# A fused decoder layer on one core: the software-pipelined loop over sequences gets another order of work on every engine

## The diff under test

Every engine's list of pieces in the loop is put into another order. On TensorE the products `xat_values`, whose stationary operand has 32 columns, stood alone, with other work between any two of them; now two follow each other four times for each sequence. The step also begins at another point of the cycle, so `pipeline` has one more step ahead (in which nothing is there to do), the load and split of a sequence are one step later, and the code ahead of the loop is gone. Two waits are new: `xat_max` on `q_pT` (a slot of `Px` that was transposed) and `mla_latents_take` on `p_s` (the last scores that read `KT`). No operation is added or taken away, and phase B is as it was. The lists of ScalarE, VectorE and GpSimd change in the same way as that of TensorE; of VectorE's the beginning is shown, of the others only what is spoken of.

```diff
@@ pipeline(), every engine @@
         def pipeline(eng, step):
 
-            for j in range(-1, LOOP_FROM):
+            for j in range(-2, LOOP_FROM):
                 step(j)
             with eng.Fori(LOOP_FROM, B - 2) as j:
@@ SyncE @@
...
-    if there(j + 2): load_xT(j + 2)
+    if there(j + 1): load_xT(j + 1)
...
-            load_xT(0)
             pipeline(sp, step)
...
@@ TensorE @@
-    if there(j - 3): xat_probs_T(j - 3, 4)
-    if there(j): mla_latents_T(j)
-    if there(j - 1): mla_values(j - 1, 1)
-    if there(j - 2): xat_keys_T(j - 2)
                 for e in early_expert(j, 0): expert(0, e)
-    if there(j - 3): xat_scores(j - 3, 7)
-    if there(j - 3): xat_probs_T(j - 3, 5)
-    if there(j): mla_query(j, 0)
-    if there(j - 1): mla_probs_T(j - 1, 2)
-    if there(j - 3): xat_values(j - 3, 3)
-    if there(j - 2): xat_queries_T(j - 2, 0)
-    if there(j - 3): xat_values(j - 3, 4)
-    if there(j - 1): mla_out_T(j - 1, 1)
-    if there(j - 3): xat_probs_T(j - 3, 6)
+    if there(j - 2): xat_queries_T(j - 2, 1)
     if there(j): mla_query_T(j, 0)
-    if there(j - 1): mla_probs_T(j - 1, 3)
-    if there(j - 1): mla_values(j - 1, 2)
-    if there(j): mla_scores(j, 0)
-    if there(j - 2): xat_scores(j - 2, 0)
-    if there(j - 3): xat_values(j - 3, 5)
-    if there(j - 1): mla_out_T(j - 1, 2)
-    if there(j): mla_query(j, 1)
-    if there(j - 2): xat_queries_T(j - 2, 1)
     if there(j - 1): mla_values(j - 1, 3)
     if there(j - 2): xat_scores(j - 2, 1)
+    if there(j): mla_query(j, 1)
     if there(j - 3): xat_probs_T(j - 3, 7)
+    if there(j): mla_scores(j, 0)
     if there(j - 3): xat_values(j - 3, 6)
+    if there(j - 3): xat_values(j - 3, 7)
+    if there(j - 2): xat_scores(j - 2, 2)
     if there(j - 1): mla_out_T(j - 1, 3)
+    if there(j - 2): xat_probs_T(j - 2, 0)
+    if there(j - 3): xat_unfold(j - 3)
+    if there(j): mla_query_T(j, 1)
+    if there(j - 2): xat_scores(j - 2, 3)
+    if there(j - 1): mla_project(j - 1)
+    if there(j - 3): xat_out_T(j - 3)
+    if there(j): mla_query(j, 2)
     if there(j): mla_probs_T(j, 0)
-    if there(j): mla_query_T(j, 1)
-    if there(j - 2): xat_scores(j - 2, 2)
-    if there(j - 3): xat_values(j - 3, 7)
-    if there(j - 1): mla_project(j - 1)
-    if there(j - 2): xat_probs_T(j - 2, 0)
+    if there(j): mla_scores(j, 1)
                 if phase_b_begins(j): prepare_T(0)
-    if there(j - 2): xat_scores(j - 2, 3)
-    if there(j - 3): xat_unfold(j - 3)
-    if there(j): mla_query(j, 2)
+    if there(j - 2): xat_probs_T(j - 2, 1)
     if there(j): mla_values(j, 0)
-    if there(j): mla_scores(j, 1)
+    if there(j): mla_query_T(j, 2)
+    if there(j - 2): xat_probs_T(j - 2, 2)
                 if phase_b_begins(j): route(0)
-    if there(j - 3): xat_out_T(j - 3)
-    if there(j - 2): xat_probs_T(j - 2, 1)
+    if there(j - 3): xat_project(j - 3)
+    if there(j): mla_out_T(j, 0)
     if there(j - 2): xat_scores(j - 2, 4)
-    if there(j): mla_out_T(j, 0)
-    if there(j): mla_query_T(j, 2)
+    if there(j): mla_query(j, 3)
+    if there(j - 1): xat_x_T(j - 1)
+    if there(j + 1): mla_latents(j + 1)
+    if there(j): mla_probs_T(j, 1)
+    if there(j - 2): xat_scores(j - 2, 5)
+    if there(j): mla_scores(j, 2)
+                for e in early_expert(j, 1): expert(0, e)
     if there(j - 2): xat_values(j - 2, 0)
-    if there(j + 1): mla_latents(j + 1)
-    if there(j - 3): xat_project(j - 3)
-                for e in early_expert(j, 1): expert(0, e)
-    if there(j): mla_query(j, 3)
-    if there(j - 2): xat_scores(j - 2, 5)
-    if there(j - 1): xat_x_T(j - 1)
-    if there(j - 2): xat_probs_T(j - 2, 2)
     if there(j - 2): xat_values(j - 2, 1)
-                for e in early_expert(j, 2): expert(0, e)
-    if there(j): mla_scores(j, 2)
     if there(j - 1): xat_qkv(j - 1)
     if there(j - 2): xat_probs_T(j - 2, 3)
-    if there(j): mla_probs_T(j, 1)
-                for e in early_expert(j, 3): expert(0, e)
     if there(j): mla_query_T(j, 3)
     if there(j - 2): xat_scores(j - 2, 6)
+    if there(j): mla_values(j, 1)
+    if there(j - 2): xat_probs_T(j - 2, 4)
+    if there(j): mla_scores(j, 3)
+    if there(j + 1): mla_latents_T(j + 1)
+    if there(j - 1): xat_keys_T(j - 1)
+    if there(j): mla_out_T(j, 1)
+                for e in early_expert(j, 2): expert(0, e)
     if there(j - 2): xat_values(j - 2, 2)
-    if there(j): mla_scores(j, 3)
+    if there(j - 2): xat_values(j - 2, 3)
+    if there(j - 2): xat_scores(j - 2, 7)
+    if there(j): mla_probs_T(j, 2)
+    if there(j - 2): xat_probs_T(j - 2, 5)
+    if there(j + 1): mla_query(j + 1, 0)
+    if there(j): mla_values(j, 2)
+    if there(j - 2): xat_probs_T(j - 2, 6)
+    if there(j - 1): xat_queries_T(j - 1, 0)
+    if there(j - 2): xat_values(j - 2, 4)
+    if there(j - 2): xat_values(j - 2, 5)
+                for e in early_expert(j, 3): expert(0, e)
+    if there(j): mla_out_T(j, 2)
+    if there(j - 1): xat_scores(j - 1, 0)
+    if there(j): mla_probs_T(j, 3)
@@ ScalarE @@
             def mla_latents_take(i):
                 have(act, p_aT, i, 1, 1)
+                freed(act, p_s, i, NCA, NCA)
                 act.activation(qAh[:], qb[:, 0:128], ACT.Copy).then_inc(a_aT, 1)
...
-    if there(j + 2): mla_split(j + 2)
...
+    if there(j + 1): mla_split(j + 1)
...
-            mla_split(0)
...
@@ VectorE: the beginning of its step, and the waits @@
+                if n >= NPX:
+                    have(dve, q_pT, i, NCX, n - NPX + 1)
+                else:
+                    freed(dve, q_pT, i, NCX, n - NPX + 1 + NCX)
...
-    if there(j - 1): mla_out_norm(j - 1, 2)
-    if there(j): mla_max(j, 0)
-    if there(j - 2): xat_max(j - 2, 0)
-    if there(j): mla_rotate_sine(j, 1)
+    if there(j): mla_query_T_take(j, 0)
     if there(j - 1): mla_out_norm(j - 1, 3)
     if there(j - 2): xat_max(j - 2, 1)
+    if there(j): mla_rotate_sine(j, 1)
+    if there(j): mla_max(j, 0)
     if there(j - 2): xat_max(j - 2, 2)
-    if there(j): mla_query_T_take(j, 1)
     if there(j - 1): xat_split_ctx(j - 1)
-    if there(j - 1): mla_norm_stats(j - 1)
     if there(j - 2): xat_max(j - 2, 3)
     if there(j - 3): xat_out_norm(j - 3)
+    if there(j): mla_query_T_take(j, 1)
+    if there(j + 1): mla_split(j + 1)
+    if there(j - 1): mla_norm_stats(j - 1)
+    if there(j - 3): xat_out_lo(j - 3)
     if there(j): mla_rotate_sine(j, 2)
+    if there(j): mla_max(j, 1)
     if there(j): mla_out_norm(j, 0)
...
```

More of the change, by code:

```diff
@@ L943, in step @@
                 for e in early_expert(j, 0): expert(0, e)
[L944 to L947, removed]
                 if there(j - 1): mla_probs_take(j - 1, 3)
                 if there(j - 3): xat_exp(j - 3, 7)
-                if there(j - 1): mla_out_take(j - 1, 2)
+                if there(j - 2): xat_queries_take(j - 2, 1)
                 if there(j): mla_query_take(j, 1)
-                if there(j - 3): xat_probs_take(j - 3, 6)
-                if there(j - 2): xat_queries_take(j - 2, 1)
-                if there(j): mla_exp(j, 0)
                 if there(j - 3): xat_probs_take(j - 3, 7)
-                if there(j - 1): mla_out_take(j - 1, 3)
-                if there(j): mla_probs_take(j, 0)
                 if there(j - 2): xat_exp(j - 2, 0)
                 if there(j - 3): xat_folded_take(j - 3)
+                if there(j - 1): mla_out_take(j - 1, 3)
+                if there(j - 1): xat_split_ctx(j - 1)
+                if there(j + 1): mla_split(j + 1)
+                if there(j): mla_exp(j, 0)
                 if there(j - 2): xat_exp(j - 2, 1)
+                if there(j - 2): xat_exp(j - 2, 2)
                 if there(j - 2): xat_probs_take(j - 2, 0)
+                if there(j - 3): xat_out_take(j - 3)
+                if there(j): mla_query_take(j, 2)
+                if there(j): mla_probs_take(j, 0)
                 if phase_b_begins(j): prepare_T(0)
-                if there(j): mla_query_take(j, 2)
-                if there(j - 3): xat_out_take(j - 3)
+                if there(j - 2): xat_probs_take(j - 2, 1)
+                if there(j - 2): xat_exp(j - 2, 3)
                 if phase_b_begins(j):
@@ L968, in step @@
                 if there(j): mla_out_take(j, 0)
-                if there(j - 2): xat_exp(j - 2, 2)
-                if there(j - 2): xat_probs_take(j - 2, 1)
+                if there(j): mla_exp(j, 1)
+                if there(j): mla_query_take(j, 3)
+                if there(j - 1): xat_split_x(j - 1)
                 if there(j + 1): mla_squares(j + 1)
                 for e in early_expert(j, 1): expert(0, e)
-                if there(j): mla_query_take(j, 3)
-                if there(j - 1): xat_split_x(j - 1)
@@ L975, in step @@
-                if there(j - 2): xat_exp(j - 2, 3)
-                if there(j): mla_exp(j, 1)
-                if there(j + 2): mla_split(j + 2)
-                if there(j - 2): xat_probs_take(j - 2, 2)
-                for e in early_expert(j, 2): expert(0, e)
[L980 to L983, removed]
```

(105 more changed lines are left out.)

## The program it belongs to

```python
x = _layernorm(x + _L0_attn_ref(x, wq_a, q_a_ln_w, wq_b, wkv_a, kv_a_ln_w, wkv_b, wo))
x = _layernorm(x + _L0_xattn_ref(x, ctx_2048, mask_SxS2, mask_BxS2, Wq, bq, Wk, bk, Wv, bv, Wo, bo))
x = _layernorm(x + _L0_ffn_ref(x, w_router, w_fc, w_proj))

# second attention (one group of heads g, r heads in it, 8 wide)
scores = jnp.einsum('bgrqd,bgkd->bgrqk', q, k) / jnp.sqrt(jnp.float32(HD))
w = jax.nn.softmax(scores masked, axis=-1)
out = jnp.einsum('bgrqk,bgkd->bgrqd', w, v)
```

## Baseline

| what | value |
|---|---|
| time before, median of 3 runs | 905.04 us (903.68 to 905.48) |
| profiled execution, own time | 904.64 us |
| its span in the profile | 902.8 us |
| TensorE matmul busy | 799.1 us (89%) |
| TensorE weight load busy (overlaps) | 675.8 us (75%) |
| VectorE busy | 655.5 us (73%) |
| GpSimd busy | 500.5 us (55%) |
| ScalarE busy | 456.7 us (51%) |
| chain that ended last, by engine | PE 49%, DVE 27%, issue 12%, POOL 6%, ACT 3% |
| granted TensorE clock, mean | 0.96 of full |

### Profiler output for the unedited kernel

One profiled execution on the slowest core, in us unless ns is written; L12 is line 12 of the kernel. 1 busy time (PEld: TensorE's weight loads), 2 busy tenths in 40 slices (PEclk: granted clock), 3 DMA queues, 4 the chain that ended last, 5 costly groups with the idle time before them and its releaser, 6 DMA issues.

```text
span 902.8 us, 18463 instructions
## 1 busy us (share of the span) xinstructions
PE 799.1 (89%) x5968; PEld 675.8 (75%) x5968; DVE 655.5 (73%) x1441; ACT 456.7 (51%) x946; POOL 500.5 (55%) x648
## 2 busy tenths in 40 slices
PE   3677899999999999999999999999888769999995
PEld 3456787787878877878788787887666558989885
DVE  1325688888888898898987988987566545584854
ACT  0414356556565565565655656556544424344432
POOL 0025658758667577585775776756455524344432
PEclk9859999999999999999999999999897869999999
DMA  8230000000000000000000000001000001010000
GB/s 317 95 152 7 13 19 8 7 25 18 7 18 17 12 18 6 24 12 12 18 12 18 18 6 15 18 8 38 1 30 1 7 7 47 1 33 13 1 25 24
DMA packets 25069, 25.48 MB, mean 28 GB/s; under 512 B 4928, under 2 KB 24128, under 8 KB 24384
## 3 DMA queue, kind: packets, MB, share of 16 engines
q1 hardware_dynamic: 25024, 24.91, 8.3%
HBM read 20.71 MB, written 4.19 MB: 28 GB/s over the span
## 4 chain that ended last, share of the span: by engine, by line
PE 49%; DVE 27%; issue 12%; POOL 6%; ACT 3%; DMA 1%; DVEq 1%; POOLq 0%; SPq 0%; ACTq 0%
PE ob L513 10%; PE qb L513 8%; PE sa L513 8%; DVE Px L1182 3%; PE ob L577 3%; PE sa L556 3%; DVE Pa L1109 2%; PE sx L647 2%; PE xo L657 2%; PE ob L584 2%; PE qb L545 2%; DVE QT L1104 2%; PE sx L637 2%; PE sa L563 2%; DVE mxx L1185 2%
## 5 line engine op out<-in xcount | busy, mean ns | idle before, releaser
L1436 POOL TENSOR_TENSOR Px<-Px,mxx 128x512 f32<-128x512 f32 x128 | 134.1, 1053 | 35.3 <-DVE mxx L1185 35.3
L1517 POOL TENSOR_TENSOR hsq<-hr 128x512 f32<-128x512 f32 x64 | 70.8, 1106 | 116.8 <-ACT hr L1021 116.7
L1421 POOL TENSOR_TENSOR rcos<-Qs,cosine 128x256 f32<-128x256 f32 x64 | 52.2, 815 | 106.0 <-ACT Qs L875 105.9
L929 ACT ACTIVATE PTx<-sx 128x512 f32<-128x512 f32 x128 | 75.8, 592 | 64.2 <-PE sx L647 55.0
L1182 DVE TENSOR_TENSOR Px<-sx,comb 128x512 f32<-128x512 f32 x128 | 87.2, 681 | 20.2 <-PE sx L637 20.2
L1430 POOL TENSOR_TENSOR Pa<-Pa,mxa 128x512 f32<-128x512 f32 x64 | 68.5, 1070 | 53.4 <-DVE mxa L1116 53.2
L921 ACT ACTIVATE Px<-Px 128x512 f32<-128x512 f32 x128 | 80.2, 627 | 35.3 <-POOL Px L1436 34.9
L1185 DVE TENSOR_REDUCE mxx<-Px 128x4 f32<-128x512 f32 x128 | 87.9, 686 | 4.4
L1021 ACT ACTIVATE hr<-sa 128x512 f32<-128x512 f32 x64 | 38.2, 597 | 102.8 <-PE sa L513 98.5
L556 PE MATMUL sa<-KT,QT 128*128 128x128 f32 x512 | 73.3, 287 | 16.2 <-DVE QT L1104 16.2
L1359 DVE TENSOR_TENSOR h2l<-hsq,h2h 128x512 fp32r<-128x512 f32 x64 | 50.0, 800 | 51.0 <-POOL hsq L1517 50.7
(11 more groups left out here) (203 smaller groups left out, 2279.3 us busy)
## 6 DMA issues: line engine op xcount, KB each, us to landing
stage<-in_wqnT SPq DMA_DIRECT2D x1, 2048.0 KB, 11.0
stage<-in_wo SPq DMA_DIRECT2D x1, 2048.0 KB, 13.3
xT<-in_xT SPq DMA_DIRECT2D x16, 128.0 KB, 2.8
stage<-in_wfc SPq DMA_DIRECT2D x1, 2048.0 KB, 7.8
stage<-in_wpj SPq DMA_DIRECT2D x1, 2048.0 KB, 13.4
x_res<-in_x SPq DMA_DIRECT2D x16, 128.0 KB, 2.0
ctxT<-in_ctxT SPq DMA_DIRECT2D x16, 128.0 KB, 2.5
x_hbm<-x SPq DMA_DIRECT2D x16, 128.0 KB, 1.7
```

The costliest lines, as they stand in the source:

```text
L929: act.activation(PTx[:, n % 2, :], sx[1][:], ACT.Copy).then_inc(b_pT, 1)
L1436: gp.tensor_tensor(scores, scores, mxx[:, n, :].unsqueeze(2).to_broadcast([128, HC, 128]), ALU.subtract)\
L1517: gp.tensor_tensor(hsq[:, m, :], hr[:, m, :], hr[:, m, :], ALU.mult).then_inc(f_q, 1)
```

## Measured

Faster: a run takes 2.4% less time than it did.

The kernel after takes 882.69 us, median of four runs (881.26 to 885.86), against 905.26 us before, median of four as well (903.68 to 905.71). The ratio is 0.9759 with an interval of 0.9727 to 0.979: faster by 22.6 us. The profiled execution took 885.86 us, with a span of 884.1 us. It is the slowest of the four, so a difference of two traces shows 18.7 us of the 22.6.

The account below looks back on a forecast made before the run. TensorE was taken to bound phase A's steady step; 0.85 us of waits and 0.7 us from paired narrow products, together 1.5 us in some 15 steps, gave 905.0 - 22 = 883 us, range 866 to 902 us.

Parts of the forecast that it names:

- That TensorE limits the step: Steady part of phase A: TensorE's matmuls are busy 34.94 us of a 36.57 us step, VectorE 32.06 us.
- Half of the waits, 0.85 us in a step: TensorE's waits for transposed queries (1.1 us) and normalised output (0.6 us): half of 1.7 us a step counted as won.
- The pairs, 0.7 us in a step: Narrow products on TensorE: each of four pairs drops one entry and one exit; the lower part, 0.7 us a sequence, taken.
- its upper end: Narrow products on TensorE: at 0.54 us for each of four pairs, the saving would be 2.2 us for a sequence.
- That a pair would make TensorE wait for ScalarE's copy: TensorE may stop 0.5 us at each of four pairs, 2 us a step, giving 912 us; chance of slower 0.14.
- That the drain and the experts stay: End of the pipeline: the drain with its early experts, like phase B, was to keep its time, no gain or loss.
- 15 x 1.5 = 22 us: Phase A's loop: some 15 of the 18 working steps are full enough to gain 1.5 us each, 22 us.

## Review

### Why the prediction was right, and where its steps missed

**The total.** Forecast were 883 us, measured 882.69 us. That it came out to the microsecond is luck. Two misses of about the same size cancel in it: a full step gave 2.26 us and not 1.5 us, and the ends of the pipeline, forecast to stay or to gain a little, gave 8.9 us back in the traces.

**The main cause.** The step of the loop fell from 36.57 to 34.31 us. With the new order on all engines but the narrow products apart, the step was 35.00 us and the kernel took 894.01 us. So 1.57 us of each step come from the order: it takes away the time in which TensorE waited for the transposed queries and the normalised output (1.64 us by the starts of its matmuls). The other 0.69 us come from four pairs: two narrow products right behind each other save one change of width. Over the whole kernel each of the two is worth about 11 us (to within a few us, as the runs with the pairs apart spread from 888 to 896 us), since the ends take back part of what the order gains in the steps. With enough work on TensorE (the narrow products made wide) both orders have the same step, 37.80 and 37.77 us, which says the same from the other side: the order removes waits and no work. Which engine's new list takes the waits away was not tried apart; all lists changed together.

**That TensorE limits the step.** This step missed for the kernel before, and holds for the kernel after. Putting three pairs together in the old order left its step at 36.57 us and the time at 905.09 us. Had TensorE been the limit, some 0.5 us of a step would have come off. The old order was held by chains over TensorE, VectorE, ScalarE and GpSimd, and by more than one: moving one subtraction of VectorE's into a hole brought nothing (904.94 us), as VectorE then waited 1.22 us for a copy of ScalarE's, and cutting 1.0 us out of a stretch of VectorE's brought 0.19 us in a step, as half of the cut was lost at once in a normalisation that may start only behind a copy of GpSimd's and then took 1.01 us instead of 0.54 us. A matmul busy share of 96% in a step did not tell this. The Trainium skill, "Perfetto Trace Analysis", section "Identifying the Most-Contended Engine", calls matmul busy time a poor measure of how close a kernel is to the limit, since pipelined matmuls look smaller in the trace, and points to the busy share of the weight loads. Here that share rose from 81% to 88% and the matmuls' from 96% to nearly 100%. Neither would have named the limit by itself: with the pairs apart, where no matmul waited, the weight loads were busy for 85%.

**Half of the waits, 0.85 us in a step.** This term was too small. It was halved on the ground that VectorE is nearly full as well. VectorE was busy for 31.63 us of the new step of 34.31 us and still never made a matmul wait in it. The order took 1.57 us off the step, all of the 1.64 us of waits but some 0.1 us.

**The pairs, 0.7 us in a step.** Right in size, 0.69 us, but only where TensorE is the limit; in the old order the same saving was worth nothing. A lone narrow product takes 0.36 us start to start and a pair 0.57 us, and the weight load stands idle for about 0.2 us at most changes of width. The 0.37 us that the prediction read behind one narrow product, and on which its upper end rested, is an exception: where no wait follows, that idle time is otherwise 0.20 us. The Trainium skill, "TensorEngine Tiling (Array Packing)", section "Key Properties", says that a change of the tiling mode drains TensorE; the trace fits this, with idle times of the weight load of 0.20 us behind all eight lone narrow products of a step and of 0.17 to 0.25 us ahead of six of them.

**That a pair would make TensorE wait for ScalarE's copy.** This was the way to the slower side, at 0.5 us a pair. In the full steps it did not happen at all: ScalarE waited 1.4 us in a step for pairs, but the list of waits has no matmul in it. In the first part of the drain, up to the eighth expert, TensorE's transpositions waited 5.4 us for such copies, against 5.6 us before, and a narrow product 0.3 us.

**That the drain and the experts stay.** This step missed. Behind the last projection the new order takes 280.6 us where the old one took 274.3 us, at nearly the same matmul busy time (236.9 and 235.9 us). With wide products, where the steps of both orders are equal, the new order makes the whole kernel 9.2 us slower, and in its trace the part behind the last projection is 9.7 us longer, and TensorE waits 22.2 us for other engines in the drain instead of 13.6 us (25.1 instead of 19.8 us with the narrow products). A likely reason is that fewer sequences are in flight there, so that pieces that fill a wait in a full step are missing; this, and the places of the early experts in the new lists, were not tried apart.

**The sum by the runs.** Twelve steps gave 27.6 us in the traces, and the fill and the drain took back 2.6 and 6.3 us; the profiled run of the new kernel was 3.2 us above its median and that of the old one 0.6 us below: 27.6 - 8.9 + 3.8 = 22.5, against 22.6 us measured. Forecast was 15 x 1.5 = 22 us; the runs have twelve steps with 2.3 us each, and a loss elsewhere in place of three more steps of gain. The fill's 2.6 us seem to belong to that run rather than to the order, as with the pairs apart the same stretch was 1.9 us shorter than before (192.7 against 194.6 us). What makes runs of the new order spread more (881 to 886 us, and 888 to 896 us with the pairs apart, against 903 to 906 us before) stays open.

### What to carry to other kernels

When a hand-made software pipeline leaves its busiest engine waiting for 1 to 2 us in a step, look at what one move would free: if several chains end at about the same time, a single move may bring next to nothing (here 0 to 0.19 us of a step), where a new order of all lists together brought 1.57 us. A saving on the busiest engine, here fewer changes between narrow and wide stationary operands, counted only once its waits were gone, so make such changes in that order and judge them together. Then count the fill and the drain apart, as an order that suits the full step can cost several us there, as it did here (6.3 us in the traces).

### What the runs showed of the hardware

- Four f32 products with 32 stationary columns, each in its own column group, take 0.36 us start to start with one change of width on either side, and 0.57 us for eight in a row; four with 128 columns take 0.89 us and eight 1.71 us. So a second four add 0.21 us and 0.82 us: the narrow ones run at about four times the pace. The Trainium skill, "TensorEngine Tiling (Array Packing)", section "Theoretical Speedup", gives up to 4 times for a dimension of 32 or less; the trace agrees once the change of width is taken off. For a group that stands alone the gain is much smaller: eight lone groups made wide lengthened TensorE's own time in a step from 34.93 us to at most 37.80 us, 0.36 us each, so a lone narrow group costs about 0.53 us in all, against 0.89 us, 1.7 times (an estimate from these steps).
- Four f32 transpositions take 0.44 us and leave four records, four ordinary f32 products with 128 stationary and 128 moving columns take 0.89 us and leave eight. The price of one can't be used for the other.
- The same subtraction of 128x256 on VectorE took 0.41 us in one step of the kernel before and 1.32 us in the next. Both times it began within 0.01 us of GpSimd's subtraction of 128x512; where VectorE's took 0.41 us, GpSimd's took 1.31 us, and where VectorE's took 1.32 us, GpSimd's took 1.03 us. GpSimd's other subtractions of 128x512 in these steps took about 1.04 us. So each time one of the two took longer when they started together, and which one changed; the steps were equally long.
